# Where in a period of the edge loop ScalarE takes the root for the norm of y

## The chip, the core and the metric
The kernel runs on one NeuronCore of a Trainium2 chip. The metric is the device time of one execution in microseconds (us). Three executions of the kernel before took 2083.26, 2078.39 and 2084.53 us; the median is 2083.26 us. Engines are called PE (TensorE, matmuls), PEld (its weight loads), DVE (VectorE), ACT (ScalarE), POOL (GpSimd) and SP (SyncE).

## What is computed
A graph attention layer over 6250 nodes and 100000 edges (256 features, 8 heads), followed by a mixture of experts (16 experts, the best 2 for each node) with a residual and a layer norm. The part that matters here:

```
h   = layernorm(layernorm(x))
e   = silu(h[src] @ Wsrc + h[dst] @ Wdst)
a   = softmax of attn . e over the edges of one dst
u   = silu(segment_sum(a * (h[src] @ Wval), dst) + h)
x   = x + u
y   = layernorm(x)      # needs sqrt(var(x) + eps), once for each tile of nodes
out = x + moe(y)
```

## The kernel before
Nodes are cut into TT = 53 tiles of 120. After a first pass that writes tables of projected nodes to HBM (until about 205 us), the edge loop handles one tile of nodes and its up to 2048 edges in each **period** (`node_periods`, L590 on). The loop is software-pipelined: in period k, every engine works on several tiles at once. Periods 8 to 43 are a hardware loop whose body holds six periods; the rest are written out. Four chunks (c = 0 to 3) of 512 edges make up a tile.

In period k, POOL does nothing but gather: 16 indirect DMAs (L823) for each tile, 848 in all, each of 128 rows of `sv_table` into one of three ring buffers. A gather may start once the ring's slot is free, that is, once PE has summed the tile three before it (`summed`).

PE in period k, in program order (`sum_tiles`): the scores of tile k-1 (L986 to L994); for each chunk c of tile k the products with the destinations (L969) and the transposes of the gathered rows (L974), which need the gathers of that chunk; between them, sums of messages of tile k-2 (L1013, chunks 1 to 3); after chunk 1, the turned weights of tile k-1 (L1003), which need the exponential of tile k-1; at the end chunk 0 of tile k-1's sum (L1013).

DVE in period k (`weigh_tiles`): two scans for the segment maxima of tile k-1 (L1691, L1693) and a difference (L1698), which start once ACT has copied the scores; a one-hot half (L1705); the one-hot of the destinations (L1684); the weighing of tile k-1 (L1714, L1720 four times), which needs the turned weights; `scale_y` of tile k-4 (L1757, L1759), which needs the root of tile k-4; the closing of tile k-2 (L1726 to L1735); and the other one-hot half (L1705 again).

ACT in period k (`edge_tiles`): copies of the scores of tile k-1 (L1328, L1329), copies for tiles k-6 and k-7 (L1304, L1310), the silu of chunk 0 (L1319), the root for tile k-4 (L1289), the waits for y of tile k-5, the wait for the difference of tile k-1 and the exponential of it (L1342), the normalisation of h (L1281, tile k-1) and of y (L1299, tile k-5), the issue of the mask loads (L1276), the silus of chunks 1 to 3 (L1319), the silu of u (L1355), the issue of more loads. Silu, root and exponential each need a function table of their own; ACT_TABLE_LOAD rows carry the line of the activation that they serve. The identities and copies need none.

Silu of chunk c frees the PSUM buffer that PE's chunk c+2 writes. The root waits for the variance of tile k-4 (`x2_known`, made by DVE in period k-1) and for `y_scaled` of tile k-6.

Of the kernel before, what the change touches and what calls it, by code (L numbers as in the profile page):

```python
# [18 lines left out]
def build_gnn_moe(nc, x, src, dst, Wsrc, bsrc, Wdst, bdst, Wval, bval, attn,  # L19
# [12 lines left out]
    TT = -(-N // TP)  # L32
# [45 lines left out]
    with ExitStack() as ctx:  # L78
# [1126 lines left out]
        def _(act):  # L1205
# [60 lines left out]
            def edge_tiles():  # L1266
                def load_rel(i, q):
                    act.dma_start(relT[q][0:TP, :], rel_rows[bass.ds(i * ET, ET)].rearrange("(a e) -> a e", a=1)
                                  .to_broadcast([TP, ET])).then_inc(rel_loaded[q], 16)

                def load_fd(i, q):
                    act.dma_start(fdp[q][0:TP, :], d16_table[bass.ds(i * TP, TP), :]).then_inc(rel_loaded[q], 16)

                def load_mask(i, q):
                    for c in range(CH):
                        act.dma_start(mask[q][32 * c:32 * (c + 1), 0:SW + 1],  # L1276
                                      mask_rows[bass.ds(i * ET + c * EC, SW + 1)].rearrange("(a e) -> a e", a=1)
                                      .to_broadcast([32, SW + 1])).then_inc(mask_loaded[q], 16)

                def normalize_h(i, q):  # L1280
                    act.activation(h_buf[q][0:TP, :], node_x[0:TP, bass.ds(i, 1), :].rearrange("p a d -> p (a d)"), ACT.Identity,  # L1281
                                   scale=h_scale[0:TP, bass.ds(i, 1)], bias=h_shift[0:TP, bass.ds(i, 1)]).then_inc(h_ready, 1)

                def take_root_y(i, k):
                    q = k % 2
                    act.wait_ge(x2_known, i + 1)
                    if k >= 2:
                        act.wait_ge(y_scaled, i - 1)
                    act.activation(y_sd[q][0:TP, :], mv_pair[q][0:TP, 1:2], ACT.Sqrt, bias=epsc[0:TP, 0:1]).then_inc(y_root_ready, 1)  # L1289

                def await_y(i, k, turns):
                    act.wait_ge(y_scaled, i + 1)
                    if k >= 2:
                        act.wait_ge(y_stored[k % 2], turns * 16)
                        act.wait_ge(y_turned, i - 1)

                def normalize_y(i, k):
                    q = k % 2
                    act.activation(y_buf[q][0:TP, :], node_x[0:TP, bass.ds(i, 1), :].rearrange("p a d -> p (a d)"), ACT.Identity,  # L1299
                                   scale=y_scale[q][0:TP, 0:1], bias=y_scale[q][0:TP, 1:2]).then_inc(y_ready, 1)  # L1300

                def keep_yT(i, k):
                    act.wait_ge(y_turned, i + 1)
                    act.copy(yT_one, y_ps).then_inc(yT_ready, 1)  # L1304

                def keep_gate(i, k):
                    act.wait_ge(gated, i + 1)
                    if k:
                        act.wait_ge(logits_ready, i * 3 - 2)
                    act.copy(gate_one[0:TP, :], gate_ps).then_inc(gate_kept, 1)  # L1310

                def store_y(i, q):
                    act.wait_ge(y_ready, i + 1)
                    act.dma_start(y_table[bass.ds(i * TP, TP), 0:D], y_buf[q][0:TP, :]).then_inc(y_stored[q], 16)

                def silu_chunk(i, c, k):
                    b = k % 3
                    act.wait_ge(z_done, i * CH + (c + 1))
                    act.activation(ring[b][:, c * J:(c + 1) * J, 0:D].rearrange("p j (k e) -> p j k e", k=KB),  # L1319
                                   zT[c % 2].rearrange("p k (j e) -> p j k e", j=J), ACT.Silu).then_inc(silu_done, 1)  # L1320

                def period(i, k, n):
                    real, behind = k < TT, 1 <= k <= TT
                    if behind:
                        act.wait_ge(scored, i)
                        if k >= 2:
                            act.wait_ge(diff_done, i - 1)
                        act.copy(S[:, HALO:HALO + EC], score_bank)  # L1328
                        act.copy(S_ends, halo_bank[:, 0:2 * HALO].rearrange("p (a b) -> p a b", a=2)).then_inc(score_kept, 1)  # L1329
                    if 6 <= k <= TT + 5:  # L1330
                        keep_yT(i - 6, k - 6)
                    if k >= 7:
                        keep_gate(i - 7, k - 7)
                    if real:
                        silu_chunk(i, 0, k)
                    if 4 <= k <= TT + 3:
                        take_root_y(i - 4, k - 4)
                    if 5 <= k <= TT + 4:
                        await_y(i - 5, k - 5, n(2, -5))
                    if behind:  # L1340
                        act.wait_ge(diff_done, i)
                        act.activation(Dm, Dm, ACT.Exp).then_inc(exp_done, 1)  # L1342
                        normalize_h(i - 1, (k - 1) % 2)
                    if 5 <= k <= TT + 4:
                        normalize_y(i - 5, k - 5)
                    if k + 1 < TT:
                        load_mask(i + 1, (k + 1) % 2)
                    if real:
                        for c in range(1, CH):
                            silu_chunk(i, c, k)  # L1350
                    if 5 <= k <= TT + 4:
                        store_y(i - 5, (k - 5) % 2)
                    if 2 <= k <= TT + 1:
                        act.wait_ge(u_ready, i - 1)
                        act.activation(u[0:TP, :], u[0:TP, :], ACT.Silu).then_inc(u_silu, 1)  # L1355
                    if k + 2 < TT:
                        load_rel(i + 2, k % 2)
                        load_fd(i + 2, k % 2)
# [3 lines left out]
                for i in range(2):  # L1362
                    load_rel(i, i)
                    load_fd(i, i)
                load_mask(0, 0)
                node_periods(act, period, 7)

            def edge_groups_path():
# [863 lines left out]
```

## Time and profile before
| | |
|---|---|
| median of 3 runs | 2083.26 us |
| profiled execution | 2082.97 us, of it the span 2081.2 us |
| edge loop, first to last gather | 205.0 to 1352.2 us |
| busy in the span: PE, PEld, DVE, ACT, POOL | 82%, 60%, 58%, 43%, 61% |
| mean granted clock of PE | 0.93 |

The profile lists groups of instructions by line with their count, mean duration and the idle time before them. The trace gives single instructions: start in us, duration, and in brackets the idle time of the engine just before and what ended it. What lies between the span and the profiled execution's time is 1.77 us.

### The profile page before, as it was taken

Reading aid. Unit: us, or ns where it says so; the run is one execution under the profiler, and the core shown is the slowest. Engines: PE = TensorE matmul, PEld = TensorE weight load, DVE = VectorE, ACT = ScalarE, POOL = GpSimd, SP = SyncE. Lnnn points to the kernel's source line nnn. Section 1 sums busy time; section 2 is a strip of 40 time slices with the busy share of each in tenths; the row PEclk is TensorE's granted clock in tenths of the full one; section 3 lists DMA queues with packets and bytes.
Section 4 is the critical chain, followed back from the end, with each engine's and each line's share of the span. In section 5 each row is a group of like instructions: output and inputs, shape, how many; then the busy total and the mean of one; then the engine's idle time right before and its main releaser. Section 6 shows DMA issues by size and latency. Waiting matters only on the chain.

```text
span 2081.2 us, 35470 instructions
## 1 busy us (share of the span) xinstructions
PE 1713.1 (82%) x11069; PEld 1256.9 (60%) x11069; DVE 1201.9 (58%) x2543; ACT 886.1 (43%) x1711; POOL 1279.7 (61%) x1250
## 2 busy tenths in 40 slices
PE   5996689988998999989989999863599999989800
PEld 3554356665665665656666666642489888888700
DVE  4454356666675665757667676659934333333356
ACT  2443244554554554545445554530034333333323
POOL 2644777777777777777777777702745544444314
PEclk9999899999999999999999999985699999999955
DMA  9544877888888888888888888813052444774496
GB/s 259 168 136 138 260 226 224 247 238 237 237 239 234 247 238 235 244 234 243 235 246 241 249 235 246 207 39 69 1 177 70 124 145 133 230 234 157 124 197 172
DMA packets 200506, 406.70 MB, mean 195 GB/s; under 512 B 38299, under 2 KB 115531, under 8 KB 200235
## 3 DMA queue, kind: packets, MB, share of 16 engines
q0 software_dynamic: 79312, 253.70, 42.1%
q1 hardware_dynamic: 89410, 100.14, 17.2%
q10 hardware_dynamic: 31641, 51.05, 9.1%
q8 instruction: 78, 1.28, 0.3%
q14 instruction: 65, 0.53, 0.1%
HBM read 353.54 MB, written 54.44 MB: 196 GB/s over the span
## 4 chain that ended last, share of the span: by engine, by line
PE 43%; POOL 15%; issue 13%; DMA 11%; DVE 9%; ACT 3%; SPq 3%; ACTq 1%; POOLq 0%; DVEq 0%
POOL mem L823 14%; PE psum L1013 9%; PE psum L1178 8%; PE psum L1189 7%; DMA mem<-sv_table,idx 6%; PE psum L969 5%; PE psum L974 4%; PE psum L936 3%; PE psum L986 2%; SPq L727 2%; DMA mem<-y_table,token_rows 2%; DMA mem<-in_w 2%; DVE mem L2152 2%; ACT L1289 1%; PE psum L938 1%
## 5 line engine op out<-in xcount | busy, mean ns | idle before, releaser
L823 POOL DMA_INDIRECT mem<-sv_table,idx x848 | 889.0, 1048 | 264.8 <-issue 258.4
L1013 PE MATMUL psum<-mem 128*120 128x264 f32 x1696 | 421.3, 392 | 0.8 <-DVE mem L1730 0.8
L1319 ACT ACTIVATE mem<-psum 128x1024 f32<-128x1024 f32 x212 | 217.2, 1024 | 380.7 <-PE psum L974 380.1
L969 PE MATMUL psum<-mem 120*128 120x512 bf16 x1272 | 318.9, 387 | 18.1 <-DVE mem L1684 18.1
L1013 PEld LDWEIGHTS psum<-mem 128*120 128x120 f32 x1696 | 298.4, 186 | 53.2 <-issue 1.0
L974 PE MATMUL psum<-ident,mem 128*128 128x128 f32 x1696 | 229.4, 279 | 55.2 <-DMA mem<-sv_table,idx 55.2
L974 PEld LDWEIGHTS psum<-ident,mem 128*128 128x128 f32 x1696 | 201.5, 144 | 111.8 <-DMA mem<-sv_table,idx 78.9
L1691 DVE TENSOR_TENSOR_SCAN mem<-mem 128x640 f32<-128x640 bf16 x53 | 79.9, 1508 | 310.1 <-ACT mem L1329 310.1
L1720 DVE TENSOR_TENSOR mem<-mem,psum 128x1024 f32<-128x1024 f32 x212 | 244.4, 1214 | 1.8
L889 POOL DMA_INDIRECT results<-mem,result_rows x114 | 112.7, 989 | 208.4 <-DVE mem L2183 163.2
L1178 PE MATMUL psum<-mem 128*128 128x128 f32 x1824 | 226.2, 277 | 7.6 <-DMA mem<-in_w 5.0
L1178 PEld LDWEIGHTS psum<-mem 128*128 128x128 f32 x1824 | 214.5, 193 | 11.5 <-DMA mem<-in_w 3.9
L1189 PE MATMUL psum<-mem 128*128 128x256 f32 x912 | 216.5, 381 | 0.0
L969 PEld LDWEIGHTS psum<-mem 120*128 120x128 bf16 x1272 | 121.4, 99 | 153.9 <-DVE mem L1684 18.2
L1481 ACT ACTIVATE mem<-psum,b_of 128x128 f32<-128x128 f32 x456 | 130.4, 369 | 186.7 <-PE psum L1178 186.7
L2181 DVE TENSOR_TENSOR mem<-psum,mem 128x256 f32<-128x256 f32 x114 | 48.4, 425 | 264.6 <-PE psum L1189 264.5
L1189 PEld LDWEIGHTS psum<-mem 128*128 128x128 f32 x912 | 165.3, 191 | 17.9
L883 POOL DMA_INDIRECT mem<-y_table,token_rows x114 | 124.2, 1089 | 39.9 <-issue 36.2
L1705 DVE TENSOR_TENSOR mem<-iota_bf,rel_col 128x960 f32<-128x960 bf16 x106 | 122.4, 1155 | 28.5 <-PE psum L1013 21.5
L1469 ACT COPY mem<-psum 128x256 f32<-128x256 f32 x114 | 42.6, 373 | 203.8 <-PE psum L1167 203.8
L1328 ACT COPY mem<-psum 128x512 f32<-128x512 f32 x53 | 31.1, 586 | 190.2 <-PE psum L994 190.2
L986 PE MATMUL psum<-mem,attn_pad 128*32 128x512 f32 x848 | 103.6, 606 | 8.8 <-issue 7.7
(244 smaller groups left out, 2158.3 us busy)
## 6 DMA issues: line engine op xcount, KB each, us to landing
mem<-in_w SPq DMA_DIRECT2D x78, 512.0 KB, 5.6
mem<-rel_rows ACTq DMA_DIRECT2D x53, 480.0 KB, 6.0
mem<-sv_table,idx POOLq DMA_INDIRECT x848, 4.1
sv_table<-mem SPq DMA_DIRECT2D x53, 240.0 KB, 2.5
d_table<-mem SPq DMA_DIRECT2D x53, 180.0 KB, 2.1
mem<-d_table ACTq DMA_DIRECT2D x53, 180.0 KB, 7.6
mem<-mask_rows ACTq DMA_DIRECT2D x212, 40.1 KB
mem<-results SPq DMA_DIRECT2D x8, 840.0 KB, 18.4
```

The source lines that it names most:

```text
L823: pool.indirect_dma_start(ring[b][:, j, 0:2 * D], None, sv_table, bass.IndirectOffsetOnAxis(idx[b][:, j:j + 1], 0)).then_inc(gathered[b][c ...
L883: pool.indirect_dma_start(tok[i % TKB], None, y_table, bass.IndirectOffsetOnAxis(token_rows[:, i:i + 1], 0)).then_inc(tok_loaded[i % TKB], 16)
L969: pe.matmul(z[:, kk, :], fdp[q][0:TP, m * D + kk * P:m * D + (kk + 1) * P], relT[q][0:TP, c * EC:(c + 1) * EC], start=(m == 0), stop=False)
L974: ins = pe.matmul(z[:, kk, j * P:(j + 1) * P], ring[b][:, c * J + j, kk * P:(kk + 1) * P], ident[:, :], is_transpose=True, start=False, st ...
L986: pe.matmul(score_bank[32 * c:32 * (c + 1), :], attn_pad[:, kk, :], ring[b][:, c * J:(c + 1) * J, kk * P:(kk + 1) * P], start=(kk == 0), s ...
L1013: ins = pe.matmul(acc_bank[0:TP, 0:ACC], onehot[:, j, :], ring[b][:, j, D:SLOT], start=(j == 0), stop=(j == TC - 1))
L1178: ins = pe.matmul(bank[2 + b][:, f * P:(f + 1) * P], w1_sb[w][:, k, f * P:(f + 1) * P], tokT[b][:, k, :], start=(k == 0), stop=(k == KB - 1))
L1189: ins = pe.matmul(bank[4 + b][:, 0:D], hidT[b][:, f, :], w2_sb[w][:, f, :], start=(f == 0), stop=(f == FB - 1))
L1319: act.activation(ring[b][:, c * J:(c + 1) * J, 0:D].rearrange("p j (k e) -> p j k e", k=KB), zT[c % 2].rearrange("p k (j e) -> p j k e", j ...
L1481: ins = act.activation(hidT[b][:, f, :], bank[2 + b][:, f * P:(f + 1) * P], ACT.Relu, bias=b1_of[:, f, bass.ds(i, 1)])
L1705: dve.tensor_tensor(onehot[:, a:a + TC // 2, :], iota_bf[:, 0:TP].unsqueeze(1).to_broadcast([P, TC // 2, TP]), rel_col[:, bass.ds(i * TC + ...
L1720: dve.tensor_tensor(v, v, w[:, c, :, 0:H].unsqueeze(3).to_broadcast([P, J, H, FH]), ALU.mult).then_inc(msg_ready, 1)
```

## The change
ACT takes the root of tile k-4 (with the load of its table) after the exponential and the two normalisations instead of ahead of them. Nothing else is edited.

```
@@ edge_tiles, period(i, k, n) of ScalarE
                     if real:
                         silu_chunk(i, 0, k)
-                    if 4 <= k <= TT + 3:
-                        take_root_y(i - 4, k - 4)
                     if 5 <= k <= TT + 4:
                         await_y(i - 5, k - 5, n(2, -5))
                     if behind:
...
                         normalize_h(i - 1, (k - 1) % 2)
                     if 5 <= k <= TT + 4:
                         normalize_y(i - 5, k - 5)
+                    if 4 <= k <= TT + 3:
+                        take_root_y(i - 4, k - 4)
                     if k + 1 < TT:
                         load_mask(i + 1, (k + 1) % 2)
                     if real:
```

## Rows read from the trace of the kernel before
**Rows 1.** The page, costliest groups: out<-in xcount, busy us, mean ns, idle before.
```profile
L823 POOL DMA_INDIRECT mem<-sv_table,idx x848 | 889.0, 1048 | 264.8 <-issue 258.4
```
**Rows 2.** The gathers' line alone: shortest, median, longest ns; first and last start.
```profile
L823 POOL DMA_INDIRECT mem<-sv_table,idx x848: 942/949/2203, 205.0 to 1351.3; - x170
```
**Rows 3.** Waits of PE: total us, times, longest.
```profile
PE psum L1003 <- ACT mem L1342: 25.7, 35, 4.7
```
**Rows 4.** ACT in order of time, period 37: start, length, engine, line.
```profile
1021.97 1.02 ACT L1319 ACTIVATE mem<-psum 128x1024 f32<-128x1024 f32 x1 [1.18 <-PE psum L974]
1023.01 1.28 ACT L1289 ACT_TABLE_LOAD   x1
...
1024.62 1.28 ACT L1342 ACT_TABLE_LOAD   x1
...
1028.84 1.02 ACT L1319 ACTIVATE mem<-psum 128x1024 f32<-128x1024 f32 x1
```
**Rows 5.** DVE in order of time, the same period.
```profile
1023.63 0.69 DVE L1698 TENSOR_TENSOR mem<-mem 128x512 f32<-128x512 f32 x1
...
1028.10 0.29 DVE L1714 COPY mem<-psum 128x128 f32<-128x128 f32 x1
...
1033.19 0.13 DVE L1757 RECIPROCAL y_scale<-y_sd 120x1 f32<-120x1 f32 x1
...
1034.69 1.15 DVE L1705 TENSOR_TENSOR mem<-iota_bf,rel_col 128x960 f32<-128x960 bf16 x1
```
**Rows 6.** PE in order of time, the same period.
```profile
1026.61 0.64 PE L1003 MATMUL psum<-ident,mem 128*128 128x128 f32 x4
...
1033.24 1.46 PE L969 MATMUL psum<-mem 120*128 120x512 bf16 x6
```
**Rows 7.** All engines in order of time, period 53, after the last gather.
```profile
1369.89 0.69 DVE L1698 TENSOR_TENSOR mem<-mem 128x512 f32<-128x512 f32 x1
...
1370.68 1.28 ACT L1342 ACT_TABLE_LOAD   x1 [1.92 <-DVE mem L1698]
```
**Rows 8.** POOL and DVE in order of time, where period 34 begins (959.08).
```profile
953.88 1.15 DVE L1705 TENSOR_TENSOR mem<-iota_bf,rel_col 128x960 f32<-128x960 bf16 x1
954.49 1.38 POOL L823 DMA_INDIRECT mem<-sv_table,idx  x1 [0.30 <-issue]
956.17 0.94 POOL L823 DMA_INDIRECT mem<-sv_table,idx  x1 [0.30 <-issue]
...
959.87 1.49 DVE L1691 TENSOR_TENSOR_SCAN mem<-mem 128x640 f32<-128x640 bf16 x1 [4.83 <-ACT mem L1329]
959.92 2.19 POOL L823 DMA_INDIRECT mem<-sv_table,idx  x1 [0.30 <-issue]
```
**Rows 9.** The same, where period 36 begins (999.49).
```profile
1000.28 1.56 DVE L1691 TENSOR_TENSOR_SCAN mem<-mem 128x640 f32<-128x640 bf16 x1 [4.85 <-ACT mem L1329]
1000.32 0.94 POOL L823 DMA_INDIRECT mem<-sv_table,idx  x1 [0.30 <-issue]
```
**Rows 10.** Gathers by period, 33, 34, 37: start:end, length, POOL busy (x), clock, DMA.
```profile
938.88:959.08 20.20, 15.63 (x16) 1.00 0.84 242
959.08:979.29 20.21, 15.94 (x15) 1.00 0.84 231
...
1019.70:1046.14 26.44, 20.34 (x21) 1.00 0.88 249
```
**Rows 11.** All engines, period 47: a gather 0.20 us behind a scan's start.
```profile
1234.51 1.49 DVE L1691 TENSOR_TENSOR_SCAN mem<-mem 128x640 f32<-128x640 bf16 x1 [4.87 <-ACT mem L1329]
...
1234.71 2.04 POOL L823 DMA_INDIRECT mem<-sv_table,idx  x1 [0.30 <-issue]
```
**Rows 12.** Gathers by period, 49 and 51.
```profile
1275.04:1296.51 21.47, 16.59 (x17) 1.00 0.87 250
...
1318.23:1340.03 21.80, 16.92 (x17) 1.00 0.79 228
```
**Rows 13.** The chain that ended last, period 55.
```profile
1390.69 1.28 ACT L1289
1391.99 0.29 ACT y_sd L1289
```

More of the change, by code:

```diff
@@ L1335, in period @@
                         silu_chunk(i, 0, k)
-                    if 4 <= k <= TT + 3:
-                        take_root_y(i - 4, k - 4)
                     if 5 <= k <= TT + 4:
@@ L1345, in period @@
                         normalize_y(i - 5, k - 5)
+                    if 4 <= k <= TT + 3:
+                        take_root_y(i - 4, k - 4)
                     if k + 1 < TT:
```

## The prediction, made before the change was run
> **What bounds the kernel now.** The edit lies in the edge loop, so I asked first which engine sets that loop's length, and the page's list of costliest groups answers it. POOL's 848 gathers take 889.0 us, 1048 ns each, and before nearly every one stands about 0.3 us of issue [rows 1]. They start between 205.0 and 1351.3 us [rows 2]: 1147 us, of which 889.0 + 258.4 = 1147.4 us are these two. POOL never waits for PE, DVE or ACT: **the loop is as long as its gathers**. A gather that nothing holds up takes 0.949 us (the median of rows 2) and with its issue 1.253 us. That gives 848 x 1.253 = 1063 us. The other 848 x (1.048 - 0.949) = 84 us are gathers that were held up, 1.6 us for each tile.
>
> By what? POOL and DVE in order of time, side by side, show it [rows 8]. DVE's L1705 runs from 953.88 to 955.03; the gather that starts inside it ends only 0.84 us behind DVE's end and takes 1.38 us. So a gather that starts while such a DVE instruction runs is finished after it, and POOL's phase is afterwards tied to DVE's end. The next gathers follow at 956.17 and then every 1.25 us, the fourth at 959.92. The next period's first scan (L1691) started at 959.87. The gather is 0.05 us too late, is held for the whole scan and takes 2.19 us. At the start of period 36 the gather comes 0.04 us behind the scan, slips in and takes 0.94 us [rows 9]. **The loop sits on the edge of a collision worth 1.25 us, a whole gather.**
>
> What the edge decides shows in the gathers counted by period [rows 10]. A window counts the gathers that straddle its borders, one too many at the end: a 20.20 us period holds 15 gathers when the gather slips in, 14 when it is caught. What is held up is 20.20 - 15 x 1.253 = 1.4 us in the first case, 20.21 - 14 x 1.253 = 2.7 us in the second. Of the 25 periods of 20.2 us or little more only five hold 14.
>
> **Second bound: PE.** A period of 20.20 us is faster than 16 gathers (20.0 us unhindered). It is PE catching up after a pause of some 5 us once in six periods (period 37, 20 gathers in 26.44 us, rows 10). In such a period PE waits for one thing of ACT and DVE, the exponential: 25.7 us in 35 waits, the longest 4.7 us [rows 3].
>
> **The change, part by part.** ACT has the same work in each period: before it loads the tables for root, exponential and silu, after it for exponential, root and silu, each 1.28 us [rows 4]. No load is saved. (The Trainium skill, "ScalarE: Activation LUTs", "What ACT_TABLE_LOAD costs", adds a drain of about 1380 ns to each switch; here the root's load starts 0.02 us behind the silu's end [rows 4], so no drain shows, and with an unchanged number of switches the sum would be the same.)
>
> *The exponential comes earlier.* Silu of chunk 0 ends at 1022.99, the root's load and the root take until 1024.62, where the exponential's load starts [rows 4]. The difference that it waits for ends at 1023.63 + 0.69 = 1024.32 [rows 5]. After the change the load starts at the later of 1022.99 and 1024.32 plus a reaction, which is 0.10 us in period 53 [rows 7]: at 1024.42. So of the 1.61 us taken from ahead of it only **0.20 us** are a gain in a steady period; the rest was hidden under DVE's scans. Bounds: 0.20 to 0.30 us, with or without the reaction. In the nine or so periods where chunk 0 was late the whole 1.6 us are taken away, but PE waits for only 0.7 us of it (25.7 less the long one, over 34 waits, is 0.62 on average). The long wait of 4.7 us is period 53's, where the load already follows the difference: no gain. The sum over PE is 25 x 0.25 + 9 x 0.7 = 12.6 us.
>
> *The silu of chunk 1 comes later.* Behind the normalisations now stand two loads and the root. It starts at 1028.84 [rows 4]; after, 1.61 - 0.20 = 1.4 us later, at 1030.25, ending 1031.27. It frees the buffer that PE's chunk 3 writes at 1033.24, or 1033.0 with PE 0.2 us earlier [rows 6]: 1.8 us of cover, hidden. Beyond those 1.8 us it would cost its excess in full.
>
> *The root comes later*: it ends near 1028.95, and DVE wants it at 1033.19 [rows 5], 4 us of cover. The root's own waits are for things of the previous period. ACT issues its mask loads ahead of its engine's work, right after the wait for the difference; they don't move. The DVE instructions of a steady period don't move against the period's start either: the weighing (L1714) starts at 1028.10 when DVE is free, while PE's turning, begun at 1026.61, is done at 1027.25 [rows 5, 6]. The half L1705 that ties POOL stays where it is.
>
> *So a steady period shrinks from its end*: PE gets from L1705's end to the next scan 0.2 us sooner. The scan then starts 4.84 - 0.2 = 4.64 us behind DVE's L1705, the gather still 4.89 us behind it [rows 8], so 0.25 us inside the scan. It is caught every time. A gather 0.20 us behind a scan's start took 2.04 us [rows 11]. **A steady period becomes 20.0 us with 14 gathers**: held up for 20.0 - 17.55 = 2.45 us instead of 1.4. PE runs faster and slows the engine that sets the pace.
>
> *What that costs.* Gathers are conserved: six periods need 96. The one with the pause takes 20 and the next 16, which leaves 60 for four; before that is 4 x 15. With 14 each only two can be steady (28), the two others wait for data and hold 16. Such 16-gather periods are held up for 21.47 - 20.05 = 1.4 to 21.80 - 20.05 = 1.75 us [rows 12]; I take 1.75, since the one behind a pause is longer still. Four periods were held up for 4 x 1.4 + (3 caught ones in 20 periods, 1.25 each, 0.2 of them in each four) 0.8 = 6.4 us; after, 2 x 2.45 + 2 x 1.75 = 8.4 us. That is +2.0 us in each group of six; periods 14 to 43 are five groups: **+10 us**. In the others the phases are mixed: 0, bounds -3 and +3.
>
> *The drain.* After the last gather the periods are a chain. In period 55 the root's load (1.28 us) and the root (0.29) stand ahead of the normalisation of y [rows 13]; afterwards this is done first, but the next root is that much later and half of it comes back: -0.7 us, bounds -1.6 and +0.5.
>
> Sum: 2082.97 + 10 - 0.7 = 2092.3 us, against the profiled execution, which is 0.3 us under the median of three. **Forecast 2092 us**, own range 2087 to 2100. The upper end: 2.0 us becomes 3.5 in each group if 16-gather periods are held up for 2.5.
>
> **Rivals.** *A: POOL's pace doesn't notice.* If catching isn't as sharp as rows 8 and 9 say, or the periods that wait for data lose what the steady ones add, the held-up time stays 84 us and only the drain counts: 2082 us. For it: 28 periods aren't steady, and there the earlier exponential moves DVE's work by up to 0.7 us either way. Against it: the steady pattern repeats to 0.02 us. The Trainium skill ("SBUF — State Buffer", "Who interferes with whom") would also lead here: it says that a DVE instruction with two SBUF inputs and no 2-port mode contends only with GpSimd's reads, and infers that descriptor generation isn't held. The scan has two SBUF inputs and held a gather for 2.19 us [rows 8], so the trace disagrees.
>
> *B: faster.* POOL is tied to DVE and DVE to PE's period, so 15 gathers could come in 20.0 us instead of 20.2. This happens if the end of L1705 moves ahead with PE rather than the next scan: the gather then keeps its place and only the hold-up of L1705 shrinks. It decides where the weighing starts on the exponential, which isn't so at 1028.10 [rows 5, 6] but is in late periods. Price: all of PE's gain, 12.6 + 0.7 = 13 us: 2070 us; half of it, 2076.
>
> *C: the later silu becomes a wait.* If PE ran over 1.8 us closer to it, each steady period would cost up to 1.4 us, 25 x 1.4 = 35 us: 2117 us. Nothing but the 1.8 us speaks to it.
>
> *D: the edit changes nothing on the engine*, because loads are placed otherwise than I take it (one of the exponential hoisted ahead of the wait, say): then the exponential gains 1.28 us more and PE all of its 0.7 us waits, 34 x 0.62 = 21 us, with the same question of POOL's phase. I count it with A and B.
>
> **Chances.** Forecast 0.48, A 0.31, B 0.18, C 0.03. Faster or slower means by over 0.3% (6 us), about what a measurement of this kernel can tell from no change. The forecast's lower end (under 2089.5) falls within it, and so does the weak half of B; C and some of A's upper end go to slower. Faster 0.17, same 0.33, slower 0.50. The range reaches from B at half its price, 2076, to 2103, where nearly every one of 20 steady periods would pay 1.05 us.
>
> **What would show it.** POOL's gathers: 848 of about 1060 ns instead of 1048, more of them near 2.0 us, and behind the start of the first scan by 0.2 to 0.3 us. Steady periods of 20.0 us with 14 gathers, about half as many of them. The exponential's load 0.10 us after the difference's end. PE's waits for it shorter, its waits for gathers longer than before. ACT's silu of chunk 1 1.4 us later in a period with no wait of PE's L969 for it. The forecast is wrong if steady periods still hold 15 gathers; then, if they are 20.0 us long, it is B.

## The result and the profile after

The changed kernel takes 2098.4 us (median of nine runs, 2092.2 to 2105.6) where the kernel before takes 2083.3 (nine runs beside it, 2073.7 to 2088.0): **1.0073 times as long, interval 1.0052 to 1.0094**, 15 us slower. Measured again on another occasion it was 1.0074 (1.0046 to 1.0102). The forecast was 2092 us in a range of 2076 to 2103. The profiled execution of after took 2102.8 us, at the upper end of its own runs, so its 19.8 us over the profiled execution of before are some 5 us more than the medians' difference.

The page's row of the gathers, after, answers to [rows 1]:

```profile
L823 POOL DMA_INDIRECT mem<-sv_table,idx x848 | 906.7, 1069 | 264.6 <-issue 251.8
```

The same 848 gathers take 17.7 us more in all, 21 ns more each. The idle time before them is the same (264.6 against 264.8). So the whole loss of the loop sits inside the gathers themselves. The line alone (shortest, median, longest; first and last start) shows that an undisturbed gather has not changed, against [rows 2]:

```profile
L823 POOL DMA_INDIRECT mem<-sv_table,idx x848: 942/946/2182, 204.9 to 1368.8; - x170
```

They still start at 205, and end 17.5 us later. I call "held up" what the gathers take beyond 848 x 0.949 = 804.8 us, as the prediction does: 84 us before, 102 after.

Gathers by period (start:end, length, POOL busy, count with one too many) show how. These are periods 40, 41 and 42, and 49 and 50 of after, against [rows 10, 12]:

```profile
1097.85:1117.77 19.92, 15.66 (x15) 1.00 0.82 229
1117.77:1137.81 20.04, 15.78 (x15) 1.00 0.83 233
1137.81:1159.31 21.50, 16.93 (x16) 1.00 0.83 228
1291.61:1313.76 22.15, 17.27 (x17) 1.00 0.81 231
1313.76:1335.32 21.56, 16.68 (x17) 1.00 0.83 242
```

I call a period of up to 20.3 us between two pauses a short one. Here it takes 19.9 to 20.0 us instead of 20.2, and it holds 14 gathers instead of 15. The gather that is missing has to be made up for later: period 42 takes 21.5 us for 15 gathers.

All engines in order of time, period 40 of after (begins 1097.85), are to be read beside [rows 4 to 6, 8]. The columns are start, length, engine, line, operation, and in brackets the idle time before and who ended it:

```profile
1098.64 1.49 DVE L1691 TENSOR_TENSOR_SCAN mem<-mem 128x640 f32<-128x640 bf16 x1 [4.72 <-ACT mem L1329]
1098.79 2.10 POOL L823 DMA_INDIRECT mem<-sv_table,idx  x1 [0.30 <-issue]
1100.16 1.49 DVE L1693 TENSOR_TENSOR_SCAN mem<-mem 128x640 f32<-128x640 bf16 x1
1101.19 1.23 POOL L823 DMA_INDIRECT mem<-sv_table,idx  x1 [0.30 <-issue]
1101.69 0.69 DVE L1698 TENSOR_TENSOR mem<-mem 128x512 f32<-128x512 f32 x1
...
1102.48 1.28 ACT L1340 ACT_TABLE_LOAD   x1 [1.34 <-DVE mem L1698]
...
1104.46 0.65 PE L1003 MATMUL psum<-ident,mem 128*128 128x128 f32 x4 [0.42 <-ACT mem L1340]
...
1105.18 0.75 DVE L1684 TENSOR_SCALAR mem<-mem,iota_p 120x2048 bf16<-120x2048 bf16 x1 [0.20 <-DVE stats L1744]
1105.41 1.28 ACT L1289 ACT_TABLE_LOAD   x1
1105.70 1.05 POOL L823 DMA_INDIRECT mem<-sv_table,idx  x1 [0.30 <-issue]
1106.45 4.62 DVE L1720 TENSOR_TENSOR mem<-mem,psum 128x1024 f32<-128x1024 f32 x4
1106.70 0.29 ACT L1289 ACTIVATE y_sd<-mv_pair,epsc 120x1 f32<-120x1 f32 x1
...
1108.31 0.94 POOL L823 DMA_INDIRECT mem<-sv_table,idx  x1 [0.30 <-issue]
1108.31 1.94 ACT L1319 ACTIVATE mem<-psum 128x1024 f32<-128x1024 f32 x2
...
1111.11 1.46 PE L969 MATMUL psum<-mem 120*128 120x512 bf16 x6
1111.21 0.13 DVE L1757 RECIPROCAL y_scale<-y_sd 120x1 f32<-120x1 f32 x1
...
1112.72 1.15 DVE L1705 TENSOR_TENSOR mem<-iota_bf,rel_col 128x960 f32<-128x960 bf16 x1
1113.29 1.40 POOL L823 DMA_INDIRECT mem<-sv_table,idx  x1 [0.30 <-issue]
1114.99 0.95 POOL L823 DMA_INDIRECT mem<-sv_table,idx  x1 [0.30 <-issue]
...
1118.66 1.49 DVE L1691 TENSOR_TENSOR_SCAN mem<-mem 128x640 f32<-128x640 bf16 x1 [4.79 <-ACT mem L1329]
1118.75 2.16 POOL L823 DMA_INDIRECT mem<-sv_table,idx  x1 [0.30 <-issue]
```

The steps of the prediction's mechanism are here. The exponential's load starts 1102.48 - (1101.69 + 0.69) = 0.10 us behind the difference. The second half of L1705 ends at 1113.87. The gather it had held ends 0.82 us behind it, the next ones follow, and the fourth starts at 1118.75, which is 4.88 us behind that end. The next scan starts at 1118.66, 4.79 behind it: 0.09 us ahead of the gather. The gather is caught and takes 2.16 us. The prediction had asked for 0.2 to 0.3 us between the two starts; in the short periods with 14 gathers they are 0.08 to 0.21 us apart. Gathers of 1.9 us or more number 9 in the whole trace of before, all inside the first scan, and 23 in that of after, 20 of them inside it. What they take beyond 0.949 us each is 10.2 us before and 25.9 after: 15.7 of the 17.7 us.

### The profile page after: what moved, and what is told of

It reads as the page before. It is cut to its first block, busy times and chain, and to the rows that moved or that the text cites. A ratio compares the mean times of both kernels' runs of the same rounds, so it can differ in the third digit from the quotient of the medians.

```text
span 2101.0 us, 35470 instructions
## 1 busy us (share of the span) xinstructions
PE 1729.1 (82%) x11069; PEld 1267.6 (60%) x11069; DVE 1200.1 (57%) x2543; ACT 884.5 (42%) x1711; POOL 1297.0 (62%) x1250
## 3 DMA queue, kind: packets, MB, share of 16 engines
q1 hardware_dynamic: 89410, 100.14, 17.2%
## 4 chain that ended last, share of the span: by engine, by line
PE 46%; POOL 15%; DMA 14%; issue 11%; DVE 10%; SPq 2%; ACT 1%; POOLq 0%; ACTq 0%; DVEq 0%
POOL mem L823 13%; PE psum L1013 11%; DMA mem<-sv_table,idx 8%; PE psum L1178 8%; PE psum L1189 8%; PE psum L969 5%; PE psum L974 5%; PE psum L936 3%; DMA mem<-y_table,token_rows 2%; SPq L727 2%; PE psum L986 2%; DVE mem L2152 1%; PE psum L938 1%; DMA mem<-in_w 1%; DVE mem L1691 1%
## 5 line engine op out<-in xcount | busy, mean ns | idle before, releaser
L823 POOL DMA_INDIRECT mem<-sv_table,idx x848 | 906.7, 1069 | 264.6 <-issue 251.8
L1013 PE MATMUL psum<-mem 128*120 128x264 f32 x1696 | 430.6, 399 | 0.8 <-DVE mem L1730 0.8
L1013 PEld LDWEIGHTS psum<-mem 128*120 128x120 f32 x1696 | 304.7, 189 | 56.0 <-issue 1.0
L969 PE MATMUL psum<-mem 120*128 120x512 bf16 x1272 | 320.0, 388 | 16.5 <-DVE mem L1684 16.5
L974 PE MATMUL psum<-ident,mem 128*128 128x128 f32 x1696 | 234.3, 283 | 72.7 <-DMA mem<-sv_table,idx 72.3
L974 PEld LDWEIGHTS psum<-ident,mem 128*128 128x128 f32 x1696 | 201.3, 145 | 136.8 <-DMA mem<-sv_table,idx 110.4
L1720 DVE TENSOR_TENSOR mem<-mem,psum 128x1024 f32<-128x1024 f32 x212 | 244.6, 1216 | 1.8
L969 PEld LDWEIGHTS psum<-mem 120*128 120x128 bf16 x1272 | 121.8, 99 | 153.5 <-DVE mem L1684 16.6
L1189 PEld LDWEIGHTS psum<-mem 128*128 128x128 f32 x912 | 165.1, 191 | 17.8
L1705 DVE TENSOR_TENSOR mem<-iota_bf,rel_col 128x960 f32<-128x960 bf16 x106 | 122.6, 1156 | 42.8 <-PE psum L1013 37.0
L1328 ACT COPY mem<-psum 128x512 f32<-128x512 f32 x53 | 31.1, 586 | 192.6 <-PE psum L994 192.6
## 6 DMA issues: line engine op xcount, KB each, us to landing
mem<-results SPq DMA_DIRECT2D x8, 840.0 KB, 19.6
```

Of the source, the lines that this page charges most:

```text
L823: pool.indirect_dma_start(ring[b][:, j, 0:2 * D], None, sv_table, bass.IndirectOffsetOnAxis(idx[b][:, j:j + 1], 0)).then_inc(gathered[b][c ...
L969: pe.matmul(z[:, kk, :], fdp[q][0:TP, m * D + kk * P:m * D + (kk + 1) * P], relT[q][0:TP, c * EC:(c + 1) * EC], start=(m == 0), stop=False)
L974: ins = pe.matmul(z[:, kk, j * P:(j + 1) * P], ring[b][:, c * J + j, kk * P:(kk + 1) * P], ident[:, :], is_transpose=True, start=False, st ...
L1013: ins = pe.matmul(acc_bank[0:TP, 0:ACC], onehot[:, j, :], ring[b][:, j, D:SLOT], start=(j == 0), stop=(j == TC - 1))
L1189: ins = pe.matmul(bank[4 + b][:, 0:D], hidT[b][:, f, :], w2_sb[w][:, f, :], start=(f == 0), stop=(f == FB - 1))
L1705: dve.tensor_tensor(onehot[:, a:a + TC // 2, :], iota_bf[:, 0:TP].unsqueeze(1).to_broadcast([P, TC // 2, TP]), rel_col[:, bass.ds(i * TC + ...
```

## Experiments

**The theory** (the edge): ACT's 0.2 us lets the first scan start on the wrong side of POOL's gather, and the gather is held for the whole scan. **The rivals**: the silu or the root that now come later hold PE or DVE up; or the order of table loads costs something in itself. The kernels below move the starts of single instructions by some tenths of a us: with a small useless instruction, with a second root, without the root's table load, or by another order of DVE's instructions. Each result is a ratio to the kernel before, run on the same chip.

### Give the 0.2 us back: a useless copy ahead of the exponential

```diff
                         act.wait_ge(diff_done, i)
+                        act.copy(pad_one[:, :], ident[:, 0:16])
                         act.activation(Dm, Dm, ACT.Exp).then_inc(exp_done, 1)
```

> The changed kernel with one small copy (128x16, about 0.2 us) on ScalarE between the wait for the difference and the exponential, in each period; the root stays behind the normalisations. It takes back only the 0.2 us by which the change lets the exponential start sooner in a steady period. Theory 'edge' (the exponential's 0.2 us shorten PE's period, the first scan then starts before the gather instead of with it, and the gather is held): steady periods go back to 20.2 us with mostly 15 gathers, and the time to that of the kernel before, ratio 0.997 to 1.003. Rival 'later work' (the root, or the silu of chunk 1, comes too late behind the normalisations): both are now 0.2 us later still, so the ratio stays at 1.007 or more.

Measured: 0.9994 (0.9975 to 1.0013), 2083.1 us. The page's row of the gathers:

```profile
L824 POOL DMA_INDIRECT mem<-sv_table,idx x848 | 889.6, 1049 | 265.5 <-issue 256.3
```

Against the changed kernel this one adds 53 copies of 0.20 us each and keeps the root behind the normalisations, and the whole 15 us are gone. The short periods take 20.2 us again, and all 20 of them between 14 and 43 hold 15 gathers. In the period that begins about 1088.3 the scan starts 4.85 us behind the end of L1705 (1083.12 + 1.15), and the gather 0.02 us behind the scan slips in. Lines of DVE are two higher in this kernel, so L1693 is its first scan:

```profile
1089.12 1.54 DVE L1693 TENSOR_TENSOR_SCAN mem<-mem 128x640 f32<-128x640 bf16 x1 [4.86 <-ACT mem L1330]
```

```profile
1089.14 0.95 POOL L824 DMA_INDIRECT mem<-sv_table,idx  x1 [0.31 <-issue]
```

That is the theory's result. By the interval, what the new order costs in itself is at most some 0.13%.

### Only the later silu, without the earlier exponential

```diff
                         normalize_y(i - 5, k - 5)
+                    if 4 <= k < TT:
+                        act.activation(pad_one[0:TP, :], epsc[0:TP, 1:2], ACT.Sqrt, bias=epsc[0:TP, 0:1])
```

On the kernel before; the exponential keeps its place, and a second root behind the normalisations moves the silu of chunk 1 by 1.6 us.

> The kernel before, with an extra root of a constant behind the two normalisations (with its table load 1.6 us), so that the exponential and the root for y stay where they are and the silus of chunk 1 start 1.6 us later, 0.2 us more than in the changed kernel. Theory 'edge': hidden, PE's chunk 3 has 1.9 us and more of cover: ratio 0.997 to 1.003, steady periods 20.2 us with 15 gathers. Rival 'later work', in the form of the silu: slower, ratio 1.007 or more, and PE waits for silu in steady periods.

Measured: 0.9993 (0.9974 to 1.0013), 2086.0 us; gathers 890.7 us. A whole load and root more in each of 49 periods cost nothing that can be measured. Rival C (the later silu becomes a wait) is refuted at a size larger than the change's own.

### Only the missing time ahead of the exponential, by another edit

```diff
-                    act.activation(y_sd[q][0:TP, :], mv_pair[q][0:TP, 1:2], ACT.Sqrt, bias=epsc[0:TP, 0:1]).then_inc(y_root_ready, 1)
+                    act.activation(y_sd[q][0:TP, :], mv_pair[q][0:TP, 1:2], ACT.Identity, bias=epsc[0:TP, 0:1]).then_inc(y_root_ready, 1)
```

On the kernel before: it leaves out the square root, and with it the table load; nothing is moved.

> The kernel before, the root for y in its old place replaced by an activation that needs no table (it leaves out the square root, so y is scaled by another factor). ScalarE has 52 table loads of 1.28 us less, some 67 us, and nothing comes later than in the kernel before. The exponential starts as early as in the changed kernel, since it is bound by the difference. Theory 'edge': slower than the kernel before although it does less, ratio 1.003 to 1.010, steady periods of 20.0 us with 14 gathers and first scans that hold a gather for 2.0 to 2.2 us. Rival 'later work': as the kernel before or faster, 0.995 to 1.002.

Measured: 1.0013 (0.9990 to 1.0036), 2086.9 us: **a miss** by the total, which lies in the range named for the rival. The trace says where the total went. The copy of the scores (L1328) with its first and last start (shortest/median/longest ns), before, after, and in this kernel:

```profile
L1328 ACT COPY mem<-psum x53: 586/586/587, 232.7 to 1366.1; 128x512 f32<-128x512 f32 x53
```

```profile
L1328 ACT COPY mem<-psum x53: 586/586/587, 234.7 to 1383.3; 128x512 f32<-128x512 f32 x53
```

```profile
L1328 ACT COPY mem<-psum x53: 585/585/586, 232.4 to 1382.2; 128x512 f32<-128x512 f32 x53
```

The loop reaches its last tile 16.1 us later than before, as in the changed kernel (17.2), and the first scan catches 23 gathers of 1.9 us or more (9 before, 20 in the changed kernel). It is the stage behind the loop that ran 11 us shorter (704.3 us from this copy to the span's end, before 715.1; the other traces, which do the same work there, have 708.7 to 718.0). A wait of that stage (PE's L1167) is 27.8 us instead of 35.8. Without the root the scale of y is another, so the experts' stage is fed other numbers; that this is why its wait is shorter is not shown. The loop of this one trace supports the theory; the total is confounded, and I leave it at that.

### Move the end of L1705 instead: DVE's small instructions last

The theory has two ends: the scan, which ACT moved, and the end of L1705, to which POOL's phase is tied. Five small DVE instructions on 120 rows, issued by three calls (L1778, L1779, L1750, L1757 and L1759 in the trace), stood ahead of L1705's second half. They can stand behind it:

```diff
                     if behind:
                         weigh(i - 1, k - 1)
-                    if gated_one:
-                        keep_top(i - 7, k - 7)
-                    if late:
-                        join_stats(i - 3, k - 3)
-                    if 4 <= k <= TT + 3:
-                        scale_y(i - 4, k - 4)
                     if 2 <= k <= TT + 1:
                         close(i - 2, k - 2, n(2, -2))
                     if behind:
                         mark_edges(i - 1, k - 1, 1)
+                    if gated_one:
+                        keep_top(i - 7, k - 7)
+                    if late:
+                        join_stats(i - 3, k - 3)
+                    if 4 <= k <= TT + 3:
+                        scale_y(i - 4, k - 4)
```

On the changed kernel:

> The changed kernel, with DVE's five small instructions between the weighing and the closing (keep_top, join_stats, scale_y, about 0.5 us) moved behind the second half of the one-hot. That half then ends some 0.2 us sooner (PE's sum becomes what the closing waits for), and the gather it releases comes 0.2 us sooner against the next scan. Theory 'edge': the gather slips in ahead of the scan; steady periods of 20.0 us with 15 gathers, held up for 1.25 us; faster than the changed kernel and than the kernel before, ratio 0.993 to 0.999. Rival: if the phase against the scan isn't what costs, the time stays that of the changed kernel, 1.007.

Measured: 0.9950 (0.9931 to 0.9969), 2076.0 us, **faster than both kernels**. POOL and DVE in order of time, at the end of its period 40 (some lines left out):

```profile
1100.41 1.15 DVE L1705 TENSOR_TENSOR mem<-iota_bf,rel_col 128x960 f32<-128x960 bf16 x1
...
1101.17 1.21 POOL L823 DMA_INDIRECT mem<-sv_table,idx  x1 [0.30 <-issue]
...
1101.62 0.17 DVE L1750 BATCH_NORM_AGGREGATE mv_pair<-stats 120x2 f32<-120x6 f32 x1
...
1106.46 0.95 POOL L823 DMA_INDIRECT mem<-sv_table,idx  x1 [0.30 <-issue]
...
1106.53 1.49 DVE L1691 TENSOR_TENSOR_SCAN mem<-mem 128x640 f32<-128x640 bf16 x1 [4.49 <-ACT mem L1329]
```

The scan now starts 4.97 us behind L1705's end (1101.56), and the gather is 0.07 us ahead of it. In every other short period the scan starts 4.86 us behind L1705's end and the gather up to 0.03 us behind the scan; it slips in there too. The period is short as in the changed kernel and full as in the one before. Gathers by period:

```profile
1085.67:1105.64 19.97, 15.39 (x16) 1.00 0.87 247
1105.64:1125.66 20.02, 15.45 (x16) 1.00 0.87 240
```

The gathers take 882.1 us in all, and none is caught at the start of a short period. This kernel and the changed one were each run again on another occasion, beside the kernel before:

> The kernel with the change and DVE's five small instructions last, once more beside the kernel before: 0.993 to 0.998 if its gain is real, 0.999 or more if it was that call's. Its steady periods: 20.0 us with 15 gathers, none held by the first scan.

> The changed kernel once more, beside the following three on the same chip. Ratio 1.005 to 1.010 to the kernel before; some 14 short periods in the loop's steady part, two of three with 14 gathers.

Measured: 0.9960 (0.9939 to 0.9981) and 1.0074 (1.0046 to 1.0102). The ratios are as expected. That no short period's gather is held by the first scan was not: in the new trace 1 of 18 short periods between 14 and 43 has its gather held and holds 14 (0 of 21 in the earlier trace), and the first scan catches 12 gathers of 1.9 us or more in the whole loop (8 in the earlier trace). On the kernel before, the same move:

> The kernel before (root ahead of the exponential) with DVE's five small instructions moved behind the second half of the one-hot, as in the kernel that had this on top of the change and took 0.995 of the time of before. Theory 'edge': the release comes some 0.15 us sooner, the four of 25 periods that lost a gather keep it, so 3 to 6 us less than before (ratio 0.997 to 0.999), and 3 to 7 us more than with the change on top, whose periods are 20.0 instead of 20.2 us: once the phase is right, the change is a gain. Rival (the move alone made the other kernel faster, by whatever it does on DVE): the same ratio as there, 0.995, with or without the change.

Measured: 1.0014 (0.9994 to 1.0035), 2084.2 us. It is not the gain of 0.001 to 0.003 that was expected, and certainly not 0.995: the move alone is worth nothing that can be measured. There the gather slips in anyway: 17 of 20 short periods between 14 and 43 hold 15 gathers before, 20 of 21 with the move. (The trace of this kernel is of its fastest execution, 2074.9 us, so its loop says little of the median.) So with the small instructions last, **the change itself is worth 1.0014 - 0.9950 = 0.6%, a gain** (0.5% with the repeat's 0.9960), and with them in their old place it is a loss of 0.7%.

### Put the phase wrong again on the faster kernel

```diff
                     if behind:
+                        dve.memset(pad_one, 0.0)
                         mark_edges(i - 1, k - 1, 1)
```

Here pad_one has 256 columns. DVE has an idle stretch behind the second half of L1705, so the 0.27 us of the memset only move its end.

> The kernel with change and small instructions last (0.995), plus a memset of 256 columns (some 0.28 us) on DVE ahead of the second half of the one-hot. DVE idles 4.9 us before its next scan, so by any count of work this is free. Theory 'edge': the gather is released 0.28 us later against the scan, starts inside it and is held: steady periods of 20.0 us with 14 gathers, the whole gain is lost, ratio 1.003 to 1.010. Rival (the gain came from less work or a shorter chain on DVE): 0.995 to 0.998, since 0.28 us lie in idle time.

Measured: 1.0155 (1.0119 to 1.0191), 2115.9 us, in the expected direction and well beyond the expected 1.010. Its trace, in order of time:

```profile
700.42 0.27 DVE L1809 MEMSET mem<- 128x256 f32 x1
700.61 1.09 DVE L1705 TENSOR_TENSOR mem<-iota_bf,rel_col 128x960 f32<-128x960 bf16 x1
...
701.06 1.46 POOL L823 DMA_INDIRECT mem<-sv_table,idx  x1 [0.30 <-issue]
...
706.37 1.49 DVE L1691 TENSOR_TENSOR_SCAN mem<-mem 128x640 f32<-128x640 bf16 x1 [4.21 <-ACT mem L1329]
...
706.58 2.04 POOL L823 DMA_INDIRECT mem<-sv_table,idx  x1 [0.30 <-issue]
```

From L1705's end (701.70) to the scan there are 4.67 us, to the gather 4.88. The page gives 925.1 us of gathers, 43.0 more than without the memset; the medians differ by 40 us (2115.9 and 2076.0). Gathers of 1.9 us or more number 52 here against 10 without the memset, and take 57.4 us beyond 0.949 each against 10.9. Of the 52, the first scan holds 38 and L1705 14, 13 of these where the memset stands ahead of it. The expectation had priced the first scan's collision in the steady periods; it came in 38 periods of 53, and L1705's beside it.

### Move the scan back in the changed kernel, three ways

First with the same memset, ahead of the scan itself:

```diff
+                    dve.memset(pad_one, 0.0)
                     dve.tensor_tensor_scan(fm, mask[q]...
```

> The changed kernel, plus the same memset on DVE right ahead of the first scan, behind its waits. It touches neither ScalarE nor its order and delays the scan, the difference and so the exponential by some 0.28 us. Theory 'edge': the gather that was 0.1 to 0.2 us late is now ahead of the scan and slips in; steady periods of 20.3 us with 15 gathers, ratio 0.998 to 1.004, so a kernel with more work and a longer chain than the changed one is faster than it. Rival 'later work' or any by length of chains: slower than the changed kernel, 1.007 to 1.015.

Measured: 1.0123 (1.0090 to 1.0156), 2106.4 us: **a miss**, slower than the changed kernel. DVE and POOL in order of time:

```profile
703.37 0.27 DVE L1691 MEMSET mem<- 128x256 f32 x1 [4.83 <-ACT mem L1329]
703.42 2.32 POOL L823 DMA_INDIRECT mem<-sv_table,idx  x1 [0.30 <-issue]
703.55 1.43 DVE L1692 TENSOR_TENSOR_SCAN mem<-mem 128x640 f32<-128x640 bf16 x1
```

The gather starts 0.13 us ahead of the scan and by the edge so far would slip in, but it takes 2.32 us. The memset, 0.05 us ahead of it, catches it, and it stays held until the scan behind is done. The pad was itself a DVE instruction that holds gathers, so it moved the edge 0.18 us earlier instead of the scan to the right. It is a bad test of the theory, though it shows that this memset catches gathers as well. So the pad had to go to another engine, ahead of the copy of the scores for which the scan waits:

```diff
+                        act.copy(pad_one[:, :], ident[:, 0:16])
                         act.copy(S[:, HALO:HALO + EC], score_bank)
```

> The changed kernel, plus a small copy (128x16, some 0.1 to 0.2 us) on ScalarE right ahead of the copy of the scores, with the root behind the normalisations as in the change. DVE runs nothing more than in the changed kernel, unlike in the kernel with the memset, whose own instruction held the gather. Everything of ScalarE in the period and the first scan come later by the pad. Theory 'edge': the scan moves to 4.8 us or more behind the one-hot's end and the gather slips in again; steady periods of 20.1 to 20.2 us, mostly with 15 gathers; ratio 0.997 to 1.003. Rival 'later work' (root and silu behind the normalisations cost the time, or PE's chain is what counts): everything is later still, ratio 1.007 to 1.012.

Measured: 1.0036 (1.0012 to 1.0060), 2093.2 us, just outside what was expected on the slow side. The copy of 16 columns moved the scan by 0.11 us, half of what was wanted, and onto the edge. Two successive period starts:

```profile
1094.81 1.49 DVE L1693 TENSOR_TENSOR_SCAN mem<-mem 128x640 f32<-128x640 bf16 x1 [4.76 <-ACT mem L1331]
...
1094.92 2.13 POOL L824 DMA_INDIRECT mem<-sv_table,idx  x1 [0.30 <-issue]
```

```profile
1114.92 0.95 POOL L824 DMA_INDIRECT mem<-sv_table,idx  x1 [0.30 <-issue]
1114.93 1.51 DVE L1693 TENSOR_TENSOR_SCAN mem<-mem 128x640 f32<-128x640 bf16 x1 [4.89 <-ACT mem L1331]
```

The first is caught, the second slips in. Of the 22 periods of up to 20.6 us half hold 14 and half 15 gathers. The third takes a copy of 128 columns:

```diff
+                        act.copy(pad_one, ident[:, :])
                         act.copy(S[:, HALO:HALO + EC], score_bank)
```

> As the kernel with the pad ahead of the copy of the scores, but with a copy of 128x128 instead of 128x16, which should delay the first scan by 0.2 us instead of 0.11 us (there it stood 4.77 or 4.90 us behind the one-hot's end, and at 4.77 the gather was held, at 4.90 not; ratio 1.004). Theory 'edge': now 4.86 us or more in every steady period, 15 gathers in 20.2 us, ratio 0.997 to 1.003, so twice the added work gives half the loss back. Rival (whatever is added to ScalarE ahead of the scores costs its time): 1.004 to 1.008.

Measured: 0.9961 (0.9941 to 0.9982), 2076.4 us. It is faster than the expected 0.997 to 1.003, and as fast as moving the small instructions. All 27 periods of up to 20.6 us hold 15 gathers, and two gathers of 1.9 us or more in the whole trace are held by the first scan:

```profile
1086.68:1106.85 20.17, 15.61 (x16) 1.00 0.84 243
1106.85:1127.08 20.23, 15.66 (x16) 1.00 0.85 245
```

**The series.** The first column says how far the first scan starts behind L1705's end in the short periods of periods 14 to 43. In most kernels two or three distances come in turn. "Held up" is what the gathers of the profiled execution take beyond 0.949 us each.

| kernel | scan behind L1705's end, us | ratio to before | gathers of 1.9 us or more | held up in all, us |
|---|---|---|---|---|
| after, small instructions last and memset ahead of L1705 | 4.67 to 4.76 | 1.0155 | 52 | 120 |
| after, memset ahead of the scan | 4.95 to 5.07, the memset 0.18 less | 1.0123 | 27 | 104 |
| after | 4.67 to 4.79; 4.96 in five | 1.0073 | 23 | 102 |
| after, copy of 16 ahead of the scores | 4.76 to 4.78; 4.89 and more | 1.0036 | 19 | 94 |
| before, small instructions last | 4.86; 4.96 | 1.0014 | 4 | 79 |
| before, without the root's table | 4.65 to 4.78; 4.96 in five | 1.0013 (another stage differs too) | 29 | 99 |
| before | 4.84; 4.96 | 1 | 9 | 84 |
| after, copy of 16 ahead of the exponential | 4.86; 4.96 | 0.9994 | 16 | 85 |
| before, second root | 4.83; 4.96 | 0.9993 | 12 | 86 |
| after, copy of 128 ahead of the scores | 4.85 to 5.16 | 0.9961 | 6 | 80 |
| after, small instructions last | 4.86; 4.96 | 0.9950 | 10 | 77 |

But for the kernel with the memset ahead of the scan, the distance sorts the kernels into two kinds and not into an order. Up to 4.80 us the gather is caught; from 4.82 us on it mostly slips in. Among the kernels in which it slips in, the distance does not explain the smaller differences. With the small instructions last on the changed kernel the short period is 20.0 us instead of 20.2, each with 15 gathers. Why the copy of 128 is as fast, though its short periods take 20.2 us, is open: periods 14 to 43 take 643.5 us there and 643.9 us with the copy ahead of the exponential, and the 5.9 us by which the rest of its loop is shorter (up to the copy of period 53) have not been traced to an instruction.

One useless copy in each period, the 128 columns ahead of the scores, is worth 1.1% to the changed kernel. Against before, each kernel's median moves by what its gathers are held up more or less, within 5 us, but for two: the one without the root's table, and the small instructions last on the kernel before (1.5 us slower with 5 us less held up). That is no further proof of the cause, since the loop's length is the sum of its gathers and their issue.

## Why the prediction was right, and where it was off

**Sign, cause and place: right.** The edge is shown, from both sides: the same loss by another edit (no root's load, seen in the loop), its undoing by a copy that does nothing (ahead of the exponential, or of the scores), and its return when L1705 is put late. That a gather 0.05 us too late is held for the whole scan was read from two places of the trace of before, and it holds in all twelve traces in which no memset stands ahead of the scan. The last gather that slips in starts 0.043 us behind the first scan's start (second root) and takes 0.95 us, as all nearer ones take 0.94 to 0.96; the first that is held starts 0.044 us behind it (before, at 830.5) and takes 2.20 us, and up to 0.3 us behind it they take 2.20 down to 1.95, without an exception. In that trace of before the steady pattern stood within some 0.02 us of the edge: the gathers of its shorter distance start 0.02 to 0.06 us behind the scan, and three of ten are caught.

**The step of ACT: right.** 0.20 us of the 1.61 were the gain; the load of the exponential starts 0.10 us behind the difference. PE's waits for it fell from 25.7 us in 35 [rows 3] to 10.6 us in 14, and its waits for gathers (L974) rose from 55.2 us in 43 to 72.3 in 56 (after, waits of PE: total us, times, longest):

```profile
PE psum L974 <- DMA mem<-sv_table,idx: 72.3, 56, 3.2
...
PE psum L1003 <- ACT mem L1340: 10.6, 14, 4.7
```

The silu of chunk 1 starts 10.46 us into the period where it was 9.14 [rows 4, 10], 1.3 us later against 1.4 forecast, and nothing waits for it or for the root: L969 starts its next chunk at 1111.11, 0.86 us behind the end of both silus (1110.25), with no wait noted, and the reciprocal at 1111.21 stands 4.2 us behind the root's end.

**The loop's steady part: right by its length, and luck is in it.** Periods 14 to 43 took 656.3 us instead of 645.8: +10.5 against a forecast of +10 (the run repeated: 654.7). But the forecast was added up from held-up time, and by that this term is mis-sized: the gathers that start in these periods are held up for 62.3 us instead of 48.0, which is +14.3 (repeated: 63.3, +15.3). The length hides it because 474 gathers start there instead of 477; the others are left for the periods behind. Two errors partly offset each other. "It is caught every time" is wrong: of 14 short periods 9 hold 14 gathers, where the forecast had 10 of 10, and 5 hold 15, in 20.1 us. The prediction had gone by the shorter of before's two distances (4.84 us; it comes in turn with 4.96) and had PE shorten it in every short period. The five are the first short one of each group of six; there the scan starts 4.96 us behind L1705's end, as before the change, and the gather 0.08 us ahead of it. What keeps that distance is not shown. Against it, the 16 periods that are not short are held up for 2.07 us on average, where I took 1.75 for those that are added and no change for those behind a pause. The latter went from 1.96 us on average to 2.55.

**The term "in the others 0, bounds -3 and +3": small as said, a little over its bound.** By held-up time, all gathers outside periods 14 to 43 lose 17.8 - 14.3 = 3.5 us, and 4.2 in the run repeated. Where they fall differs between the two. By length, the copy of period 53 comes 17.3 us later in the profiled execution: 10.5 from periods 14 to 43, 6.8 from periods 44 to 52 (202.9 us instead of 196.1, with two gathers more in them) and nothing from the first 13. In the run repeated it comes 19.6 us later: 8.2 from before period 14, 8.9 from periods 14 to 43 and 2.4 from the rest (198.6 us). So a stretch of this loop can't be told to better than some us from one trace, and of before there is only one. The sum of the forecast came to +9.3 us; the medians say +15.2. Of the 5.9 us that are missing, 4.3 are the steady part's, as held-up time shows it.

**The drain: right.** From the copy of period 53 to the last copy of the gate took 33.1 us before and 32.3 after, -0.8 against -0.7. The load of the exponential in period 53 waits for the same thing as before [rows 7]; its idle time is longer, since the root no longer stands in it:

```profile
1387.94 1.28 ACT L1340 ACT_TABLE_LOAD   x1 [3.53 <-DVE mem L1698]
```

The sum for the profiled execution is then 17.3 - 0.8 + 3.3 = 19.8 us. The last term is the stage behind the loop, 3.3 us longer in this execution. It does the same work, and what makes it differ isn't settled. In the twelve traces with the same work there it takes 708.7 to 718.0 us, so 3.3 us are no sign of the change.

**Rivals.** A (POOL does not notice) is refuted: 18 us more of held-up time. The Trainium skill's inference in "SBUF — State Buffer", "Who interferes with whom", that spoke for it, differs from these rows and the rows decide. Only the inference is contradicted: the gather also reads its indices (`idx`), so these rows can't say whether it is a read or the making of descriptors that is held. B (faster, 15 gathers in 20.0 us) did not happen, but it describes what another order of DVE makes of the change: it asked for L1705's end to move ahead with PE instead of the scan, and where the order of DVE does that by hand, 15 gathers stand in 20.0 us and the time is 2076 us. C is refuted by the second root. D did not happen: the loads are where I had put them.

**Open.** What in a DVE instruction holds POOL is not isolated; I know which of this kernel's do. Whether DVE could take the root itself was not tried. The loss of the kernel without the root's load in the total could not be separated from its other y.

## What to carry to other kernels

Where one engine issues without a pause and another engine's instructions hold it, the time hangs on who starts first, and a speed-up elsewhere of 0.2 us can cost a whole issue. Before an edit to such a loop, look up the two starts to 0.01 us, and move the one that holds the rhythm (here the end of L1705) along with the one that you shorten. If a change that starts something earlier loses, put a small useless instruction ahead of it, on an engine that does not itself hold the other one. If the loss goes, it is a matter of phase (who starts first), and then a reordering can have the gain, as here (2076 us against 2083 before and 2098 after).

## What the hardware showed that was not expected

- Whether a gather is held is decided within 0.01 us: 0.043 us behind a scan's start it takes 0.95 us, 0.044 us behind it 2.20 us, and nothing lies between.
- A gather that is held ends a fixed time behind the DVE instruction that holds it, wherever in it the gather starts: 0.75 to 0.77 us behind a scan's end, some 0.82 us behind that of L1705. The gather of 1.23 us in the rows of period 40 starts in the second scan (L1693) and ends at 1102.42, 0.77 us behind it.
- Not every DVE instruction holds gathers. The four of L1720 (one input from PSUM, 4.6 us together) run over gathers of 0.94 to 0.96 us in every trace.
- Those that hold here are the scans (gathers up to 2.2 us), L1705 (up to 1.9) and the additions L1735 and L1740 (up to 1.2), whose inputs both lie in SBUF. But L1684 holds too, with one tensor from SBUF (120x2048 bf16, 0.75 us): the gather at 1105.70 takes 1.05 us and ends 0.82 us behind it. So two inputs from SBUF are not the condition.
- A DVE memset of 0.27 us holds a gather too, and hands it on: 2.32 us for a gather started 0.05 us behind the memset and 0.13 us ahead of the scan that follows it.
- A copy of 16 columns on ACT takes 0.20 us, but the copy behind it starts 0.11 us after it, so that DVE's scan was only 0.11 us later.
- The records of DVE's instructions overlap in the same way: the scan behind the 0.27 us memset starts 0.18 us after it.
